# Two 16-head attentions: q and k kept as fp32r parts in lanes of 32 rows, maxima taken over 1024 keys at once

**Trace summary.** One profiled execution on the slowest core, in us unless ns is written; L12 is line 12 of the kernel. 1 busy time (PEld: TensorE's weight loads), 2 busy tenths in 40 slices (PEclk: granted clock), 3 DMA queues, 4 the chain that ended last, 5 costly groups with the idle time before them and its releaser, 6 DMA issues. The chain is left out here.

```text
span 852.6 us, 11217 instructions; the slowest of 8 cores (839.7 to 852.6 us)
## 1 busy us (share of the span) xinstructions
PE 694.1 (81%) x3515; PEld 436.4 (51%) x3515; DVE 531.8 (62%) x1182; ACT 354.5 (42%) x737; POOL 209.1 (25%) x261
## 2 busy tenths in 40 slices
PE   7799984689988799776797799619999966678798
PEld 5577762123332478563445798401244255544687
DVE  2599964676860259567973688449775123665276
ACT  3345542014657245324472455340255712255354
POOL 2464502001112023179702354001000000600033
PEclk9899986557999789887898999765599986779899
DMA  3423013110100021315300542322210002110143
GB/s 86 138 88 111 1 25 89 57 43 1 44 2 1 1 75 38 127 38 148 111 1 2 146 117 83 102 58 45 78 47 1 20 0 88 44 34 1 27 95 86
DMA packets 39410, 49.03 MB, mean 58 GB/s; under 512 B 13487, under 2 KB 30063, under 8 KB 38967
## 3 DMA queue, kind: packets, MB, share of 16 engines
q1 hardware_dynamic: 39351, 48.32, 19.9%
HBM read 44.28 MB, written 2.45 MB: 55 GB/s over the span
## 5 line engine op out<-in xcount | busy, mean ns | idle before, releaser
L1857 DVE TENSOR_REDUCE a1x_maxima<-a1x_bank 128x1 f32<-128x512 f32 (+3 forms) x128 | 68.2, 585 | 29.1 <-PE a1x_bank L1707 16.7
L1893 ACT ACTIVATE a1x_probs<-a1x_e_bank 128x1024 f32<-128x1024 f32 (+3 forms) x64 | 52.5, 865 | 71.6 <-PE a1x_e_bank L1779 71.0
L1857 DVE TENSOR_REDUCE b1x_maxima<-b1x_bank 128x1 f32<-128x512 f32 x96 | 59.5, 683 | 21.8 <-PE b1x_bank L1707 21.5
L1893 ACT ACTIVATE b1x_probs<-b1x_e_bank 128x1024 f32<-128x1024 f32 x48 | 46.8, 1022 | 62.0 <-PE b1x_e_bank L1779 62.0
L1707 PE MATMUL a1x_bank<-a1a_k_slot,a1a_q_slot 72*128 72x512 bf16 (+3 forms) x128 | 50.2, 442 | 15.5 <-DMA a1a_q_slot<-scratch_causal_q_parts 12.5
L1707 PE MATMUL b1x_bank<-b1a_k_slot,b1a_q_slot 72*128 72x512 bf16 x96 | 47.6, 525 | 17.5 <-DMA b1a_q_slot<-scratch_enc_q_parts 17.2
L1707 PEld LDWEIGHTS a1x_bank<-a1a_k_slot,a1a_q_slot 72*128 72x128 bf16 x128 | 12.9, 106 | 56.1 <-DVE a1x_maxima L1857 32.3
L1673 POOL TENSOR_SCALAR_AFFINE_SELECT a1x_probs<-a1x_probs 128x256 f32<-128x256 f32 x32 | 12.9, 406 | 112.8 <-ACT a1x_probs L1893 112.3
L683 ACT ACTIVATE f1e_high<-f1e_hidden 128x512 fp32r<-128x512 f32 x36 | 22.8, 633 | 38.1 <-DVE f1e_hidden L703 37.8
L1707 PEld LDWEIGHTS b1x_bank<-b1a_k_slot,b1a_q_slot 72*128 72x128 bf16 x96 | 9.5, 106 | 56.3 <-DVE b1x_maxima L1857 31.4
L1779 PE MATMUL a1x_e_bank<-a1a_q_slot,a1a_k_slot 75*128 75x512 bf16 (+3 forms) x128 | 35.6, 372 | 1.6 <-ACT a1x_probs L1893 1.3
(11 more groups left out here) (592 smaller groups left out, 1866.7 us busy)
## 6 DMA issues: line engine op xcount, KB each, us to landing
g_w_raw<-in_win_experts SPq DMA_DIRECT2D x32, 192.0 KB, 2.3
g1e_share<-scratch_combine SPq DMA_DIRECT2D x32, 192.0 KB, 3.1
f1e_share<-scratch_combine SPq DMA_DIRECT2D x9, 512.0 KB, 4.4
g2e_share<-scratch_combine SPq DMA_DIRECT2D x32, 128.0 KB, 3.4
f_w_raw<-in_moe_w SPq DMA_DIRECT2D x9, 384.0 KB, 3.1
a1a_k_slot<-scratch_causal_k_parts SPq DMA_DIRECT2D x12, 192.0 KB
f2e_share<-scratch_combine SPq DMA_DIRECT2D x9, 256.0 KB, 3.3
b1x_window<-scratch_bias_table SPq DMA_DIRECT2D x6, 320.0 KB, 4.8
```

What stands on the lines that cost most here:

```text
L1857: dve.tensor_reduce(maxima[:, k0 // NC, col:col + 1], from_bank[:, 0:width], AX, ALU.max).then_inc(taken, 1)
L1893: act.activation(probs[u % 2][:, 2 * pair:2 * pair + 2, 0:width], e_bank[pair][:, :, 0:width], ACT.Exp, scale=scale).then_inc(exp_done, 1)
```

**Timings so far.**

| what | value |
|---|---|
| time, median of 3 (lowest, highest) | 890.44 us (854.26, 906.68) |
| the profiled execution: its time, its span | 854.26 us, 852.6 us |
| PE busy / weight load | 694.1 us (81%) / 436.4 us |
| DVE busy | 531.8 us (62%) |
| ACT busy | 354.5 us (42%) |
| POOL busy | 209.1 us (25%) |
| causal attention, first score product to last `att` product | 155.5 to 281 us |
| encoder attention, first score product to last exponential | 573.5 to 682 us |

**Computes.**

```python
# layer 0: x is (2, 1024, 128), 16 heads of 8
q, k, v = jnp.split(x @ W_attn + b_attn, 3, axis=-1)      # each to (B, 16, 1024, 8)
scores = jnp.einsum('bhqd,bhkd->bhqk', q, k) / jnp.sqrt(jnp.float32(Hd))
scores = jnp.where(causal[None, None], scores, -jnp.inf)
probs = jax.nn.softmax(scores, axis=-1)
o = jnp.einsum('bhqk,bhkd->bhqd', probs, v)
return o @ W_proj + b_proj

# layer 1: the reshape mixes tokens and features, so that each "head" has 64 tokens' rows,
# 1024 positions and 8 features
qm = q.reshape(d_batch * NB_HEADS, q_len, d_head)          # km, vm likewise
att = jax.nn.softmax(jnp.einsum('nqd,nkd->nqk', qm, km), axis=-1)
att_out = jnp.einsum('nqk,nkd->nqd', att + batch_pos, vm)
```

**Change tried.** The 24 rows that one head needs (three products of a high and a low fp32r part, 8 features each), and two rows for the negated maximum in two parts, stand in a lane of 32 partitions; four lanes fill the array's 128 rows. The projection weights repeat each head's columns three times, so that the projection itself lays a lane out; ScalarE rounds it to fp32r and VectorE keeps the high part or the rest by row. For the causal attention nothing goes through DRAM; the encoder attention stores and loads the finished rows, on two queues. In the attention the first pass fills two banks (1024 keys) per reduce, with two such buffers; a turn transposes the maxima and VectorE adds them into the query slot, without a DMA. The second pass has three one-bank buffers and one exponential per lane of up to 512 columns. GpSimd's select is gone and a mask product is added behind the second-pass product of a diagonal tile.

```diff
+LANE = 32
+TERMS = 3 * HD
+LOW_BLOCK = (1, 2)
 LANES = 4
...
-PRODUCTS = PARTS * PARTS * HD
-ROWS = PRODUCTS + PARTS
...
+        return lane % self.per_group
...
-        self.q_slot = [phase.sb(f"q_slot{s}", [128, LANES, NC], BF16) for s in range(self.slots)]
-        self.k_slot = [phase.sb(f"k_slot{s}", [128, lanes.per_group, L], BF16) for s in range(self.slots)]
+        self.q_slot = [phase.sb(f"q_slot{g}", [128, NC], F32R) for g in range(lanes.groups)]
+        self.k_slot = [phase.sb(f"k_slot{g}", [128, L], F32R) for g in range(lanes.groups)]
         self.v_aug = phase.sb("v_aug", [128, lanes.heads, K_TILES, 32])
-        self.ones = phase.sb("ones", [PARTS, 128], BF16)
-        self.stored, self.set = [phase.sem(f"{m}_parts_stored") for m in "qk"], phase.sem("slots_set")
-        self.ones_loaded = phase.sem("ones_loaded")
-        self.stores = [0, 0]
-        self.shares = 1 if lanes.causal else lanes.per_group
-        self.slot_loaded = [[phase.sem(f"slot_loaded{s}{e}") for e in range(self.shares)]
-                            for s in range(self.slots)]
-        self.mask_f = phase.sb("mask_f", [128, 128])
+        self.neg_wide = phase.sb("neg_wide", [128, Q_TILES, LANES, LANE])
...
+    def store(self, engine, m, rows, i):
+        src = rows[LANE * i:LANE * i + LANE]
+        if m == 1:
+            dst = self.dram["enc_k_rows"][:, :, chunk(i, L // LANES)].rearrange("n r q -> r n q")
+        else:
+            dst = self.dram["enc_q_rows"][i // 2, :, :, chunk(i % 2, L // LANES)].rearrange("n r q -> r n q")
+        engine.dma_start(dst, src).then_inc(self.stored[m], 16)
+    def load_keys(self, engine, group):
+        src = self.dram["enc_k_rows"][2 * group:2 * group + 2].rearrange("n r t -> (n r) t")
+        for half in range(2):
+            engine.dma_start(self.k_slot[group][64 * half:64 * half + 64, :].bitcast(F32), src
+                             ).then_inc(self.keys_loaded[group], 16)
+    def load_queries(self, engine, group):
+        for half in range(2):
+            src = self.dram["enc_q_rows"][half, 2 * group:2 * group + 2].rearrange("n r q -> (n r) q")
+            engine.dma_start(self.q_slot[group][64 * half:64 * half + 64, :].bitcast(F32), src
+                             ).then_inc(self.queries_loaded[group], 16)
...
-def cut_parts(dve, act, engine, items, first, acc, rest, acc_done, left, cut, slots):
-    n = len(items)
-    if engine is act:
-        for i in range(n + PARTS - 1):
-            for piece in range(PARTS):
-                k = i - piece
-                if 0 <= k < n:
-                    size, bias, parts = items[k]
-                    act.wait_ge(left[piece], k + 1)
-                    act.activation(parts[piece], rest[k % slots][:, 0:size].rearrange(
-                        "p (n t) -> p n t", n=parts[piece].shape[1]), ACT.Copy).then_inc(cut[piece], 1)
...
-                dve.tensor_tensor(left_over, left_over, parts[piece - 1], ALU.subtract).then_inc(left[piece], 1)
...
+        items = [(m, g, at) for g in range(G) for m, at in ((1, 0), (1, NC), (0, 0))]
+        N = len(items)
+        ACCS, SLOTS = 4, 4
...
+            narrow.wait_tables(act)
+            for i, (m, g, at) in enumerate(items):
+                act.wait_ge(whole_done, i + 1)
+                if i >= SLOTS:
+                    act.wait_ge(rows_done, i - SLOTS + 1)
+                act.activation(high[i % SLOTS][:], whole[i % SLOTS][:], ACT.Copy,
+                               scale=narrow.row_kind[:, m, 1:2]).then_inc(high_done, 1)
...
+            def rows(i):
+                m, g, at = items[i]
+                into = (narrow.k_slot if m else narrow.q_slot)[g]
+                dve.wait_ge(high_done, i + 1)
+                dve.scalar_tensor_tensor(out=into[:, at:at + NC], in0=whole[i % SLOTS][:],
+                                         scalar=narrow.row_kind[:, m, 0:1], in1=high[i % SLOTS][:].bitcast(F32),
+                                         op0=ALU.mult, op1=ALU.subtract).then_inc(rows_done, 1)
+            for i, (m, g, at) in enumerate(items):
+                dve.wait_ge(acc_done, i + 1)
+                if i >= SLOTS:
+                    dve.wait_ge(rows_done, i - SLOTS + 1)
+                dve.tensor_scalar(whole[i % SLOTS][:], acc[i % ACCS][:], early["attn_qk_b"][:, m, g:g + 1],
+                                  None, ALU.add).then_inc(whole_done, 1)
+                if i >= 2:
+                    rows(i - 2)
+                if i >= N - K_TILES:
+                    value(i - (N - K_TILES))
...
+            sp.wait_ge(rows_done, QUARTER)
+            for i in (0, 1):
+                narrow.store(sp, 1, flat(rows[1]), i)
+            sp.wait_ge(rows_done, N)
+            for i in (0, 1):
+                narrow.store(sp, 0, flat(rows[0]), i)
+            sp.wait_ge(narrow.stored[1], 16 * LANES)
+            narrow.load_keys(sp, 0)
...
+    BANKS, SCORES, PROBS = 2, 3, 3 if causal else 2
...
+    firsts = [("max", g, qt, lane) for g in range(groups) for qt in range(Q_TILES) for lane in range(LANES)]
+    per_group = Q_TILES * LANES
+    BEHIND = 2
...
+        share = lead + (NF - lead) * u / (NU - 2 * K_TILES / 3)
+        need = firsts.index(("turn", units[min(u + 1, NU - 1)][0])) + 1
+        return NF if u >= NU else min(NF, max(need, round(share)))
...
+        ahead = [("scores", u + 1, lane) for lane in range(LANES)] if u + 1 < NU else []
+        first = [("scores", 0, LANES - 1)] if u == 0 else []
+        order += first + [("item", item) for item in share[0:1]] + ahead[0:1]
+        order += [("item", item) for item in share[1:2]] + ahead[1:3]
         order += [("item", item) for item in share[2:3]]
-        order.append(("values", u))
+        order += [("values", u)] + ahead[3:4]
...
-        bank = [p.ps(f"bank{s}") for s in range(BANKS)]
-        e_bank = [p.ps(f"e_bank{s}", [128, 2, NC]) for s in range(2)]
...
+        bank = [p.ps(f"bank{s}", [128, 2 * NC]) for s in range(BANKS)]
+        e_bank = [p.ps(f"e_bank{s}") for s in range(SCORES)]
...
-            def rows(g):
-                s = g % 2
-                sp.wait_ge(taken, place["turn", g] + 1)
-                sp.dma_start(q_slot[g % narrow.slots][PRODUCTS:ROWS, :, :], max_rows[s][:]).then_inc(rows_set[s], 16)
...
-            def clear(u):
-                for pair in range(2):
-                    pool.wait_ge(exp_done, 2 * u + pair + 1)
-                    square = probs[u % 2][:, 2 * pair:2 * pair + 2, 0:128]
-                    pool.affine_select(square, square, [[0, 2], [1, 128]], ALU.is_ge, 0.0, base=0,
-                                       channel_multiplier=-1).then_inc(cleared, 1)
...
             def first_pass(item):
-                _, g, qt, lane, k0, width = item
-                into, s = bank[place[item] % BANKS], g % narrow.slots
-                share = lanes.head(lane) if narrow.shares > 1 else 0
-                if place[item] == first_item[g, share]:
-                    narrow.wait(pe, g, share)
-                diagonal = causal and k0 + width == q_at + (qt + 1) * 128
-                mm = pe.matmul(into[:, 0:width], q_slot[s][0:PRODUCTS, lane, chunk(qt, 128)],
-                               k_slot[s][0:PRODUCTS, lanes.head(lane), k0:k0 + width],
-                               start=True, stop=not diagonal)
-                if diagonal:
-                    mm = pe.matmul(into[:, width - 128:width], ident_bf[:], mask[:],
-                                   start=False, stop=True)
+                _, g, qt, lane = item
+                into, at = bank[place[item] % BANKS], lane_rows(lane)
+                if place[item] == first_item[g]:
+                    narrow.wait(pe, g)
+                for k0 in range(0, keys(qt), NC):
+                    width = min(NC, keys(qt) - k0)
+                    diagonal = causal and k0 + width == keys(qt)
+                    mm = pe.matmul(into[:, k0:k0 + width], q_slot[g][at, chunk(qt, 128)],
+                                   k_slot[g][at, k0:k0 + width], start=True, stop=not diagonal)
+                    if diagonal:
+                        mm = pe.matmul(into[:, k0 + width - 128:k0 + width], ident_bf[:], mask[:, 0, :],
+                                       start=False, stop=True)
                 return mm
...
-                    mm = pe.matmul(into[0:PARTS * 16, 0:128], max_parts[:].rearrange("p i c -> p (i c)"),
-                                   ident_bf[:], start=True, stop=True)
+                    for qt in range(Q_TILES):
+                        mm = pe.transpose(into[:, chunk(qt, 128)],
+                                          neg_wide[:, qt, :, :].rearrange("p l r -> p (l r)"), sbuf["ident"][:])
...
+            def scores(u, lane):
                 g, kt, lo, width = units[u]
-                s = g % narrow.slots
-                if pair == 0 and (u == 0 or units[u - 1][0] != g):
-                    pe.wait_ge(rows_set[g % 2], 16 * (g // 2 + 1))
-                if u >= 1:
```

(137 more changed lines are left out.)

299 lines of the change are left out of this document (102 added, 197 removed).

**Estimate beforehand.** TensorE's fixed order was taken to set the pace before the change, ScalarE after it. Savings summed to 50 us, less 10 for stalls; from 854.3 us the prediction was 815 us, range 795 to 852.

**Effect.** The kernel now needs 17.9% more time.

The kernel takes 1015.11 us (median of 12 runs; 1009.56 to 1033.95), against 865.98 us for the kernel before (median of 14). The ratio is 1.179, with a 95% interval of 1.173 to 1.185: slower by 18%. It is taken over fast runs alone, since some executions of either kernel fall in a slower state of the chip, and so it is not the ratio of the two medians. The profiled execution of the kernel after spans 1011.1 us, 158.5 us more than the 852.6 us of before.

What follows compares the result with a forecast made beforehand.

Steps and rivals of the forecast that it cites:

- four lanes overlap on TensorE and ScalarE becomes the limit: Attention steps: four lanes of 32 rows overlap on TensorE, ScalarE sets the pace, a step costs about 2.4 us.
- ScalarE's 597 ns per activation of 512 columns: Attention steps: the measured activation time from which the forecast took a step of about 2.4 us.
- 32 us saved in the steps: Steps of both attentions: encoder 74.5 to about 59 us (15 saved), causal 91.5 to about 74 us (17 saved).
- 10 us off for stalls of the fixed order and for the masks: Both passes: 10 us taken off the savings for TensorE's fixed order, few buffers, and mask products between lane products.
- The turn of the maxima without a DMA: Between first and second pass: losing the DMA saves 6 of 9 us in the encoder, about 5 in the causal attention.
- The preparation of q and k: Before the attentions: causal saves 1 us without the DRAM round trip, encoder some 6 by cheaper cutting and two queues.
- The rival: Attention steps: thinner products stay at clock 0.50, lanes do not overlap, 166 us become about 200, kernel about 872; chance 0.08.

**Why the prediction was wrong: the thin products held TensorE at half clock.**

**The main cause.** The change puts each score product on 32 of the array's 128 rows (before: 72 and 75), and TensorE then runs at a granted clock of 0.50, 1.2 GHz, through both attentions, where it had run at about 0.9 of 2.4 GHz. It was not idle: it is busy for 193 of 201 us in the causal steps. The effect was made in both directions. With the kernel before changed so that its bf16 score products read 32 rows, in the same order, the clock of its encoder steps (from the first to the last second-pass product) fell from 0.92 to 0.50 with TensorE busy for 129.00 of 129 us, that of its causal steps from 0.90 to 0.54, and the kernel took 959.6 us beside 855.2: 104 us for the rows. With the kernel after changed so that its score products read all 128 rows, with the same masks and type, the clock rose from 0.50 to 0.90 in the steps of both attentions and the kernel fell from 1011 us (span) to 893 us. These are 118 of the 158.5 us that the change had added. They contain shorter waits for weight loads as well, so the 104 us are the better price of the clock. Both runs also had the scale of the exponentials at 0.01, and the clock moved opposite ways in them.

The Trainium skill, page "TensorE: Matmul & The Clock Gate", section "What's actually happening", says that the gate sets its ratio "based on how busy the PE has been recently". Here the traces bear that out only if busy is not the matmul time of the profile: with thin rows and 100% busy the clock was 0.50, with full rows and 92% busy it was 0.90. The measurement decides: how many rows the products read counts. What exactly the chip takes account of, the runs do not tell.

**The rest of the loss is smaller, and most of it depends on the clock.** Mask products over all rows between lane products cost 54 us in the causal attention at the lower clock (233 to 179 us without them): 27 us are the 128 mask products themselves, of 0.21 us each, and as much again is put down to the lane products between them, which can't overlap and have their weight loads stand alone; no run parts the two. With full rows at the upper clock the same masks cost 7.6 us. The weight load of a lane product takes 0.28 us of the 0.72 that a product of 512 columns holds TensorE, because it is fp32r; with bf16 slots it takes 0.10 us and the causal attention went from 233 to 200.5 us, with the clock at 0.53 instead of 0.50 in its steps as a part of it. These sums overlap with each other and with the clock, and are not to be added. With full rows and no masks the kernel still took 881 us, 26 above the one before, and the cause of these 26 us is open. In the encoder steps TensorE was busy for 89.8 of 97 us, where it had been busy for 74.75 of 75. Weight loads wait longer for ScalarE there, 20.6 us against 6.2, which fits the fixed order with its three one-bank buffers; but only 7 of the 22 us more are idle time of TensorE, and no run changed the buffers.

**Step by step.**

- That four lanes overlap on TensorE and ScalarE becomes the limit, at 2.4 us a step of four lanes. Wrong, and this is the step that failed: it took for granted that TensorE keeps the clock it had before. Lanes overlap in the encoder attention (three products end within 0.80 us), and seldom in the causal one, where 128 mask products stand between them. But even where they overlap a step takes 134 us / 24 = 5.6 us, against 3.1 before. The value product, which the change left as it was, takes 1.94 us at the lower clock, against 1.07 before; all value products of the encoder steps keep TensorE busy for 44.5 us against 25.5, and the second-pass score products for 45.5 against 29.5, so that the overlap of lanes won back only a part. ScalarE's 597 ns per activation of 512 columns was right, and did not matter.
- 32 us saved in the steps. Wrong for the same reason: 92 us became 201 and 75 became 134, so 168 us more.
- 10 us off for stalls of the fixed order and for the masks. Far too small: the masks alone were 54 us at this clock.
- The turn of the maxima without a DMA saves 6 us (encoder) and 5 us (causal). Right in kind: from the turned maxima to the first second-pass product it was 9.1 us and is now 0.7 us in the encoder attention. The time from the first score product to the first second-pass product shrank by 7.5 us there (32.4 to 24.8), and by 3.6 us in the causal attention.
- The preparation of q and k saves 1 us (causal) and 6 us (encoder). Measured: the causal one costs 1.6 us more, the encoder's saves 7.7 us.
- The rival, at a chance of 0.08: thin products leave TensorE at 0.50, the 166 us of steps become about 200, and the kernel takes about 872 us (its own terms give 870). The mechanism was named and its size was wrong. The granted clock nearly halves, from 0.9 to 0.5, and TensorE set the pace already, so 166 us of steps had to become 166 times 0.9 / 0.5, about 300 us, before any new mask or weight load; they became 335. The chance of 0.08 was not worked out from any row. One row was a warning that busy time does not settle the clock: in the lead of the kernel before (its first group's maxima), with 72-row products, TensorE was busy for 25.3 of 28 us and still at 0.50.

**What to carry to other kernels.**

Before products are thinned to lanes of 32 rows, price the stage at half clock, as these kernels had it: TensorE time of everything that runs among them, dense products too, times 0.9 / 0.5. If TensorE bounds the stage, the overlap of lanes has to win back more than that, and here it did so nowhere. Lanes overlap only if nothing over all rows stands between them, so masks and other full-row products are to be gathered behind a run of lanes, not set behind each; and a busy share near 100% does not mean the upper clock, which is to be read beside it (here 100% busy at 0.50).

**What the runs showed of the hardware that was not expected.**

- The granted clock went with the rows that the score products read, and not only with the time in use. 32 rows without a gap, bf16: 0.50. 128 rows with 8% idle, fp32r: 0.90. First pass on 32 rows and second pass on 128: 0.80 and 0.76.
- A weight load stands alone at each change between a lane's product and a mask product over all rows, and its length goes with the type: 0.28 us for fp32r on 32 rows at 1.2 GHz, 0.10 for bf16. Between products on the same rows it was hidden: 32 rows in bf16 (0.43 us from product to product, all of it columns), and 128 rows in fp32r (0.23 us at 2.4 GHz, of which 0.21 are columns). The Trainium skill, page "TensorE: Matmul & The Clock Gate", section "The mechanism", says that a load is pulled ahead when its row group does not conflict with a product in flight, or when it goes to the background weight buffer. The loads hidden on the same rows fit the second case; the loads at a change of rows show that neither holds there.
- The same section of that page of the Trainium skill says that products on different row tiles overlap. The encoder attention agrees: three lane products end within 0.80 us where one takes 0.79.
- A mask product of 128 bf16 columns behind a 32-row product costs 0.21 us from start to start at 1.2 GHz, twice its 0.11 us of columns, since its own load of 0.10 us stands alone too.
